# Batches 2 and 3 of the first layer: where the residual is added to the shared expert's sums, and when the fourth batch's rows are summed

**Profiler page.** The page is one execution under the profiler, slowest core; times in us unless marked ns, Lnnn a source line. Parts: engine busy times, 40 slices in busy tenths (PEclk is TensorE's granted clock), DMA queues, the critical chain, the costliest instruction groups (busy, mean ns, idle before and its releaser), DMA issues.

```text
span 604.5 us, 9686 instructions
## 1 busy us (share of the span) xinstructions
PE 509.4 (84%) x3244; PEld 400.9 (66%) x3244; DVE 454.7 (75%) x987; ACT 338.0 (56%) x622; POOL 374.2 (62%) x306
## 2 busy tenths in 40 slices
PE   8988888999999695479548956899788899999995
PEld 5665565899879454366436645454248599999994
DVE  3455486557537999999989999999858766656577
ACT  4444463344545779566956597689133254555535
POOL 1011105747775879987898699789621577767650
PEclk9999998999999798599867985999879899999998
DMA  4252301623232766375535444544100111112313
GB/s 130 57 184 90 120 0 48 223 67 88 67 72 85 263 196 220 113 234 184 195 116 178 146 145 141 175 140 128 33 19 1 36 48 47 47 47 52 83 63 105
DMA packets 43328, 66.30 MB, mean 110 GB/s; under 512 B 7521, under 2 KB 21414, under 8 KB 42896
## 3 DMA queue, kind: packets, MB, share of 16 engines
q1 hardware_dynamic: 36352, 44.31, 23.3%
q0 software_dynamic: 4768, 9.32, 6.1%
q10 hardware_dynamic: 2160, 12.06, 6.0%
HBM read 57.60 MB, written 8.52 MB: 109 GB/s over the span
## 4 chain that ended last, share of the span: by engine, by line
PE 42%; DVE 21%; issue 15%; POOL 14%; DMA 5%; ACT 2%; SPq 0%; POOLq 0%; ACTq 0%; DVEq 0%
PE ps L748 6%; PE ps L760 6%; PE ps L752 6%; PE ps L784 5%; PE ps L776 5%; DVE wide L2014 4%; POOL w L2156 4%; DVE ps L2007 4%; DMA w<-bc_rows 3%; POOL wide L2156 3%; PE ps L936 2%; DVE w L2014 2%; DVE work L1685 1%; DMA rows<-xn_rows,source 1%; POOL rows L2242 1%
## 5 line engine op out<-in xcount | busy, mean ns | idle before, releaser
L2242 POOL DMA_INDIRECT rows<-xn_rows,source x78 | 76.8, 985 | 70.9 <-DVE place L1694 25.3
L2014 DVE TENSOR_TENSOR_SCAN wide<-work,ps 128x512 f32<-128x512 f32 x86 | 99.8, 1201 | 2.1 <-POOL wide L2156 0.9
L2007 DVE TENSOR_TENSOR ps<-ps,w 128x512 f32<-128x512 f32 x128 | 81.4, 681 | 1.1 <-DMA w<-bc_rows 1.0
L1386 ACT ACTIVATE work<-work,a_neg 128x512 f32<-128x512 f32 x86 | 56.8, 712 | 15.4 <-DVE wide L2014 9.7
L1744 DVE TENSOR_TENSOR wide<-wide,ps 128x512 f32<-128x512 f32 x39 | 26.8, 688 | 41.4 <-PE ps L752 40.5
L940 PE MATMUL ps<-ident,w 128*128 128x128 f32 x192 | 34.0, 335 | 27.2 <-POOL w L2156 27.2
L2156 POOL TENSOR_TENSOR wide<-wide,w 128x1024 f32<-128x1024 f32 x22 | 52.0, 2364 | 5.5 <-DVE wide L2014 5.5
L2156 POOL TENSOR_TENSOR w<-wide,w 128x1024 f32<-128x1024 f32 (+1 forms) x21 | 48.9, 2332 | 10.2 <-DVE wide L2014 9.9
L940 PEld LDWEIGHTS ps<-ident,w 128*128 128x128 f32 x192 | 28.3, 174 | 37.4 <-POOL w L2156 32.5
L2014 DVE TENSOR_TENSOR_SCAN w<-rows,ps 128x512 f32<-128x512 f32 x42 | 48.7, 1201 | 0.0
L940 PE MATMUL ps<-ident,wide 128*128 128x128 f32 x192 | 30.8, 314 | 16.4 <-POOL wide L2156 16.4
(11 more groups left out here) (347 smaller groups left out, 1293.4 us busy)
## 6 DMA issues: line engine op xcount, KB each, us to landing
w<-bc_rows SPq DMA_DIRECT2D x128, 256.0 KB, 3.5
w<-in_w ACTq DMA_DIRECT2D x2, 2304.0 KB, 9.7
wg<-in_wg ACTq DMA_DIRECT2D x1, 2304.0 KB, 10.7
wd<-in_wd ACTq DMA_DIRECT2D x4, 576.0 KB, 5.7
wu<-in_wu ACTq DMA_DIRECT2D x4, 576.0 KB, 4.6
w<-y_choice SPq DMA_DIRECT2D x8, 256.0 KB, 4.2
y_slots<-yout SPq DMA_DIRECT2D x20, 64.0 KB, 2.7
rows<-xn_rows,source POOLq DMA_INDIRECT x78, 2.6
```

Source lines behind the costliest of these rows:

```text
L1386: last = A(dA[n % 3][:, h, lo:S], delta[n // NS % 2][:, h, lo:S], ACT.Exp, scale=a_neg[:, j + h * NS:j + h * NS + 1])
L2007: V.tensor_tensor(dbu[:, h, :], du[:, h, :], bc_all[j % 4][:, 0:S], ALU.mult).then_inc(dbu_set, 1)
L2014: V.tensor_tensor_scan(st[n % 3][:, h, :], dA[n % 3][:, h, :], dbu[:, h, :], 0.0, ALU.mult, ALU.add).then_inc(st_set if h else st_half, 1)
L2242: G.indirect_dma_start(out=xin[i % RING][:, :], out_offset=None, in_=xn_rows, in_offset=bass.IndirectOffsetOnAxis(ap=source[:, i:i + 1], a ...
```

**Timings so far.**

- median of 3 runs: 606.32 us (604.05 to 609.58)
- profiled execution, its own time: 606.35 us
- its span in the trace: 604.5 us
- PE busy: 509.4 us (84%)
- DVE busy: 454.7 us (75%)
- ACT busy: 338.0 us (56%)
- POOL busy: 374.2 us (62%)
- chain that ended last: PE 42%, DVE 21%, issue 15%, POOL 14%, DMA 5%, ACT 2%

**Reference program.**

```
x = layernorm(x + attention(x))            # x: 4 batches x 512 rows x 128
x = layernorm(x + shared(x) + routed(x))   # first MoE; routed: top 2 of 8 experts
x = layernorm(x + selective_scan_block(x)) # 16 states, 256 channels
x = layernorm(x + second_moe(x))

def first_moe(x):
    shared = silu(x @ w1s) @ w2s
    routed = sum over the 2 chosen experts e of gate_e * (silu(x @ w1_e) @ w2_e)
    return x + shared + routed             # then layernorm

def step(h, inp):                          # once per row, for each channel and state
    dA = exp(delta * A)
    h = dA * h + (delta * u) * B
    y = sum over states of h * C
```

**Patch.** For batches 2 and 3 of the first layer TensorE opens each sum of the shared down product with a multiplication by the identity that brings in the residual rows, and ScalarE copies the sums to `x_all` in two copies (`take_base`), one after the first decay and one after the second. VectorE no longer adds (`add_base` for these two batches). For batch 3 the scaling of the routed rows goes from state 4 to state 1 of batch 1, the adding from state 7 to 4, the statistics from 9 to 7, the factors from 10 to 8.

```diff
--- before.py
+++ after.py
@@ -604,10 +604,16 @@
                     pe.wait_ge(*xT_set[0].at(ROUTED))
                 elif b == 3:
                     pe.wait_ge(*base_set[l].at(b - 1))
+                turned_in = l == 0 and b >= 2
+                if turned_in:
+                    pe.wait_ge(*kept[0].at(b + 1))
                 for q in parts:
+                    if turned_in:
+                        mm_(ps[:, sy_bank(l, b), q * P:(q + 1) * P], ident[:, :], x_tile(b * QT + q), start=True, stop=False)
                     for j in range(HB):
                         last = mm_(ps[:, sy_bank(l, b), q * P:(q + 1) * P], (own_T[b] if l else sT[b % 2])[:, j, q * P:(q + 1) * P],
-                                   (wd if l else w2)[:, NE * HID + j * D:NE * HID + (j + 1) * D], start=(j == 0), stop=(j == HB - 1))
+                                   (wd if l else w2)[:, NE * HID + j * D:NE * HID + (j + 1) * D],
+                                   start=(j == 0 and not turned_in), stop=(j == HB - 1))
                 if QT - 1 in parts:
                     last.then_inc(sy_ps[l].sem, 1)
 
@@ -1386,6 +1392,12 @@
                     last = A(dA[n % 3][:, h, lo:S], delta[n // NS % 2][:, h, lo:S], ACT.Exp, scale=a_neg[:, j + h * NS:j + h * NS + 1])
                 last.then_inc(dA_set, 1)
 
+            def take_base(b):
+
+                act.wait_ge(*sy_ps[0].at(b + 1))
+                act.wait_ge(*base_set[0].at(b))
+                cp(x_seq(b), tiles(bank(sy_bank(0, b)))).then_inc(base_set[0].sem, 1)
+
             def scale_fetched(g):
                 if g == 2:
                     act.wait_ge(gates_set, 1)
@@ -1419,11 +1431,15 @@
                 after, before = b > 0, b < NB - 1
                 act.wait_ge(delta_set, b + 1)
                 decay(b * NS, 0)
+                if b == 0:
+                    take_base(2)
                 if after:
                     take_du(b)
                 for j in range(NS):
                     if j < NS - 1:
                         decay(b * NS + (j + 1), j + 1)
+                    if b == 0 and j == 0:
+                        take_base(3)
                     if before and j == 0:
                         scale_rows(b + 1)
                     if before and j == 2:
@@ -1436,7 +1452,7 @@
                             act.wait_ge(*sy_ps[0].at(NB))
                         w, name = ((wd, "wd"), (wu, "wu"))[b]
                         act.dma_start(w[:, k * n:(k + 1) * n], a[name][:, k * n:(k + 1) * n]).then_inc(ld_f1, 16)
-                    if (b, j) in ((0, 1), (1, 4)):
+                    if (b, j) in ((0, 1), (1, 1)):
                         scale_fetched(b + 2)
                     if b < 2 and j == 13:
                         late_apply(b + 2)
@@ -2018,11 +2034,9 @@
                 after, before = b > 0, b < NB - 1
                 for j in range(NS):
                     def between():
-                        if (b, j) in ((0, 5), (1, 9)):
+                        if (b, j) in ((0, 5), (1, 7)):
                             dve.wait_ge(y_added, 2 * (b + 1))
                             added_stats(b + 2)
-                        if b == 0 and j in SHARED_AT:
-                            add_base(0, 2 + SHARED_AT.index(j))
                         if after and j == 2:
                             gate_sum(b - 1)
                         if after and j == 6:
@@ -2157,9 +2171,9 @@
                                     bc_all[j % 4][:, S:2 * S].unsqueeze(1).to_broadcast([P, own, S]), ALU.mult).then_inc(hc_set, 1)
                     if j == 6 and b > 0:
                         inverse_std(1, b - 1)
-                    if (b, j) in ((0, 2), (1, 7)):
+                    if (b, j) in ((0, 2), (1, 4)):
                         add_rows(b + 2)
-                    if (b, j) in ((0, 6), (1, 10)):
+                    if (b, j) in ((0, 6), (1, 8)):
                         late_scales(b + 2)
                     if j in (9, 10, 11, 12) and b < NB - 1:
                         next(size)
```

**Forecast.** The prediction took VectorE and GpSimd, alternating in the scan of batches 0 and 1, to set the pace. Gains of 0.87 and 2.6 us sum to 3.5 us, giving 602.8 us, range 599.8 to 606.0 us.

**Effect.** Faster: a run takes 1.0% less time than it did.

The changed kernel took 601.11 us (median of 4 runs, 599.13 to 601.80) against 607.34 us for the kernel before in the same comparison (4 runs, 604.05 to 609.58). The ratio is 0.9895 with a 95% interval of 0.9860 to 0.9931, which is 4.2 to 8.5 us less. The profiled execution took 600.79 us and its span is 598.9 us, where the span before was 604.5 us.

A forecast was written before the change was run, and what follows sets the result against it.

The forecast's parts named there:

- Two adds off VectorE in batch 0: Batch 0: adds of 0.68 and 0.67 us leave VectorE; GpSimd's second product bounds the fourth scan, so about 0.87 us gained.
- The adding and the statistics of batch 3: Batch 1: with the adding at state 4, rows are ready and VectorE's 1.45 us wait before the statistics goes; not counted again.
- The factors of batch 3 out of GpSimd's run without a pause: Batch 1: 3.26 us of factors leave GpSimd's run but push state 9's product to about 294.3 us; about 2.6 us gained.
- The other side: Batch 1: ScalarE's copies hold back convolution and GpSimd's early train, VectorE waits; about 1.5 us of loss, 607.8 us.
- A sum of 3.5 us: Whole kernel: 0.87 us from batch 0 plus 2.6 us from batch 1, with nothing behind running to a fixed time.

**Why the prediction was right, and where it wasn't.**

The main cause of the measured outcome is that the run of VectorE and GpSimd through batches 0 and 1 of the scan became 3.8 us shorter. From the start of the shared down product to the last step-size operation of batch 2 the kernel before took 123.27 us in both of its profiles, the changed kernel 119.48 and 119.46 us. With only the two adds gone from VectorE it took 122.10 us, with only the places of batch 3 moved 120.67 us, and the two gains, 1.17 and 2.60 us, add up. The forecast was 602.8 us with a range from 599.8 to 606.0; it came to 601.11 us.

- **Two adds off VectorE in batch 0, forecast 0.87 us of their 1.35: mis-sized.** The step that failed is that the fourth scan "may not start before GpSimd's second product has ended". In the changed kernel it started at 209.03 us and that product ended only at 209.37 us. A scan writes one of three state buffers, so the fourth needs the buffer of the first, and so GpSimd's first product, over by about 207 us (half of the 4.68 us that the two products take from 204.69 us). GpSimd set no bound, and both adds counted for what their places had taken, 0.59 us each from their start to the scan behind them, 1.18 us together. Measured: 1.18 us.
- **The adding and the statistics of batch 3, forecast that VectorE's wait of 1.45 us goes: right.** VectorE stood 1.45 us for GpSimd's adding at state 9, and stands 0 at state 7. The adding went into GpSimd's idle time before the product of state 6, which fell from 2.23 to 0.74 us.
- **The factors of batch 3 out of GpSimd's run without a pause, forecast 2.6 us in all and the 1.45 not counted again: right in sum.** Batch 1 gained 2.61 us. The forecast reckoned it from the factors, 3.26 us less the 0.65 us by which they push back the product of state 9. In the trace that product came 0.74 us later against batch 1's last step-size operation, and the run from it to batch 2's got 3.35 us shorter (19.80 to 16.45): the two small misses cancel. With the factors alone put back to state 10 only 1.06 us were lost, so 1.55 us belong to the adding and the statistics, by which VectorE stopped waiting. Both ways of counting give the same sum since the factors can stand at state 8 only because the rows are there early.
- **The other side, that ScalarE's copies hold up decays and convolution (607.8 us): did not happen.** The copies took 0.57 and 0.60 us, the rows of batch 1 were scaled 1.4 us later against the first mark (8.26 us behind it before, 9.63 after), and no scan in batches 0 and 1 waited for a decay.
- **A sum of 3.5 us, and within 1% with a chance of 0.86: too low.** The path gained 3.8, the time 6.2 us by the medians (4.2 to 8.5 by the ratio's interval) and 5.8 us in a second comparison (3.8 to 7.9). The ratio 0.9895 lies just past the 1% line, to which the forecast gave a chance of 0.12; the second comparison, 0.9904, lies just within it. The forecast has no term for the other 2 us or so, nor for the variation of TensorE's granted clock.

The remaining 2 us are not settled. As a time they are poorly known: 5.8 us less by the second comparison, of which 3.8 are the path, leaves 2.0 with about 2 us on either side. In the profiles they lie behind batch 2's last step-size operation. From there to the first expert of the second MoE the kernel before took 164.89 and 164.69 us, the changed kernel 162.80 and 164.85, the adds alone 162.67, the places alone 162.56, the changed kernel with the factors late 162.71, and with useless additions on GpSimd 163.02.

Between the first profiles of the two kernels, 1.69 of these 2.09 us lie in one place, from the start of the last products of the scan to the output products: 6.18 us before, 4.49 after. In the kernel before these products were:

```profile
432.25 2.63 PE L936 MATMUL ps<-w,ident 128*128 128x512 f32 x4 [2.77 <-POOL w L2156]
434.68 1.91 PE L948 MATMUL ps<-w,ident 128*128 128x512 f32 x2
436.38 1.26 PE L950 MATMUL ps<-w,ident 128*128 128x512 f32 x2
```

After the change the same three groups took 1.98, 1.02 and 1.02 us. The granted clock was 0.68 of full speed from 432 to 436 us before, and 1.00 from 428 to 436 us after. But a second profile of the changed kernel had the low level there too (0.62, and again 6.18 us), and a second profile of the kernel before the high one (1.00, and 4.49 us). That one lost its time earlier, and again with a low clock: 0.50 and 0.66 from 324 to 332 us in place of 0.97 and 1.00, which made ScalarE late and three scans of batch 2 wait for its decays, 1.48 us up to the last step-size operation of batch 3. With the places alone, and with the factors late, the last products ran in part at the low clock too (6.00 and 6.11 us to the output products), but the time came back just behind: from the output products to the first expert it was 37.76 and 37.81 us in place of 39.91, with a clock of 1.00 from 444 to 452 us where the kernel before had 0.89 and 0.50.

So the traces show that stretches at the low clock cost 1.5 to 1.7 us each, and that where they fall changes between two executions of one kernel. Whether the change makes them rarer is open. Five of the six profiles with some part of the change were short and both of the kernel before long, but with the whole change in place and 2.9 us of useless additions on GpSimd's path the kernel came back to a ratio of 0.9982 (0.9954 to 1.0011), for a path 0.85 us shorter. Its profile was short all the same (163.02 us). Its time fits a gain outside the path of nothing, and one of up to 1.9 us as well.

**What to carry to other kernels.**

Where two engines take turns in setting the pace, measure from a mark before the change to one behind it on each engine. The distances to the step-size operations of batches 1 and 2 came out within 0.02 us of each other where a kernel was profiled twice, while whole executions of one kernel differed by 5 to 7 us. A distance that crosses a stretch where TensorE's clock matters is not so steady: from batch 2's to batch 3's it was 56.68 and 58.16 us in two profiles of the kernel before. An off-path piece of work is best put where its engine waits anyway; look for the run without a pause on the slower engine and take out of it what need not be there. Before an engine's product is taken as a bound, count the buffers: here three of them made the fourth scan wait for the first product and not for the second.

**What the runs showed of the hardware.**

- The changed kernel, the same in both profiles, came to the start of the shared down product, ahead of the scan, at 190.51 and 192.41 us, and the four kernels with part of the change or with the added operations at 190.35 to 194.31 us, the kernel before at 190.18 and 190.61 us.
- TensorE's granted clock was at its low or its high level at the same two matmuls of one kernel in two executions, 1.90 and 1.02 us, after the same idle time of 2.77 us before the products ahead of them. The Trainium skill, "TensorE: Matmul & The Clock Gate", section "What's actually happening", says that the monitor behind the gate runs freely and doesn't start over with the kernel, so that the point of change differs from run to run. The two profiles of the changed kernel agree in that the point differs from run to run; no run here shows the monitor itself.
- In the kernel before, from the first product of line 987 to the first of line 901 early in batch 2's part of the scan, it took 7.84 us with a granted clock of 0.50 and 0.66 (324 to 332 us) and 5.90 us with 0.97 and 1.00, in two profiles of one kernel.
- Three back-to-back additions of 128x512 on GpSimd took 3.0 us, 1.0 each. Of the two additions for batch 3 the second, which waits for the first, starts 1.36 us behind it, and the product behind that one starts 1.23 us later. The three read one block twice and the two read different ones; which of this makes the difference no run here shows.
